# Sampled attention: the context product one head at a time

## What was changed

The context product is made head by head: 32 value features are the weights and the 32 columns of the same head move through, into the 32 partitions of that head. A pair thus takes 32 small matmuls instead of 8 of 128 by 128, and only the wanted blocks are made. The result of a pair takes half of each of the two PSUM banks, and pairs alternate between the halves, so the product waits for the copy of two pairs ago and no longer for that of the pair before; one semaphore increment is added on TensorE after the waits. ScalarE copies a pair out with one instruction over 128 partitions instead of four over 32.

```diff
--- before.py
+++ after.py
@@ -756,7 +756,7 @@
         Wk, Wv, bk, bv = (k["weights"][n] for n in ("xWk", "xWv", "xbk", "xbv"))
         ip = Interpolation(m, U, WQ, 2, 64, m.ps("small", [P, 512]))
         ps_kv, ps_s = lead.open(ctx), m.ps("s", [P, 2, 512])
-        ps_at, ps_av = m.ps("at", [P, KC, P]), m.ps("av", [P, 2, KC, P])
+        ps_at, ps_av = m.ps("at", [P, KC, P]), m.ps("av", [P, 2, 512])
 
         c_in = m.count("c_in", 16)
         q_in, q_spread = m.count("q_in", 16), m.count("q_spread")
@@ -954,12 +954,15 @@
             def context(t, j):
                 pe.wait_ge(at_cp.sem, at_cp.at(t.r, j + 1))
                 pe.wait_ge(v_cp.sem, v_cp.at(t.r, j + 1))
-                pe.wait_ge(av_cp.sem, av_cp.at(t.r, j))
-                for u in range(U):
-                    b, g = u % 2, u // 2
-                    rows = slice(b * 64, b * 64 + W)
-                    mm = nc.tensor.matmul(ps_av[:, b, g, :], V[t.p][rows, j, g * P:(g + 1) * P], AT[rows, g, :],
-                                          start=True, stop=True)
+                pe.wait_ge(av_cp.sem, av_cp.at(t.r, j - 1))
+                m.settle(pe)
+                for g in range(KC):
+                    for b in range(2):
+                        rows, to = slice(b * 64, b * 64 + W), (j % 2 * KC + g) * L
+                        for hq in range(HQ):
+                            one = slice(hq * HD, (hq + 1) * HD)
+                            mm = nc.tensor.matmul(ps_av[one, b, to:to + L], V[t.p][rows, j, g * P + hq * HD:g * P + (hq + 1) * HD],
+                                                  AT[rows, g, hq * L:(hq + 1) * L], start=True, stop=True)
                 mm.then_inc(av_ps.sem, 1)
 
             def group(t, last):
@@ -1039,13 +1042,9 @@
                 act.wait_ge(av_ps.sem, av_ps.at(t.r, j + 1))
                 if j == 0:
                     act.wait_ge(c_out[t.p].sem, c_out[t.p].at(t.i, 0))
-                for hq in range(HQ):
-                    rows = slice(hq * HD, (hq + 1) * HD)
-
-                    mm = nc.scalar.activation(
-                        cT[t.p][rows].rearrange("p c (q b) -> p b c q", b=BG)[:, 2 * j:2 * j + 2],
-                        ps_av[rows, :, :, hq * L:(hq + 1) * L], ACT.Copy)
-                mm.then_inc(av_cp.sem, 1)
+                half = slice(j % 2 * KC * L, (j % 2 + 1) * KC * L)
+                nc.scalar.activation(cT[t.p][:].rearrange("p c (q b) -> p b c q", b=BG)[:, 2 * j:2 * j + 2],
+                                     ps_av[:, :, half].rearrange("p b (c q) -> p b c q", c=KC), ACT.Copy).then_inc(av_cp.sem, 1)
                 if j == PAIRS - 1:
                     act.wait_ge(av_cp.sem, av_cp.at(t.r, PAIRS))
                     act.dma_start(a["c_scr"][bass.ds(t.r, 1)].rearrange("o p k t -> (o p) k t"), cT[t.p][:]).then_inc(c_out[t.p].sem, 16)
```

## The computation

```python
K, V = k @ Wk.T + bk, v @ Wv.T + bv           # k = v = context, 257 x 512 per sequence
Qp = layernorm(x) @ Wq.T + bq
off = Qp @ Woff.T + boff                      # 16 heads x 5 offsets per query
loc_x = mod(ref + off + loc, length - 1)
ix = ((loc_x / 256 * 2 - 1 + 1) * 257 - 1) / 2
i0 = floor(ix); i1 = i0 + 1; w1 = ix - i0; w0 = 1 - w1
sk = 0.5 * (w0 * gather(Kh, i0) + w1 * gather(Kh, i1))
sv = 0.5 * (w0 * gather(Vh, i0) + w1 * gather(Vh, i1))
attn = softmax(einsum('bhqd,bhqkd->bhqk', Qh / sqrt(32), sk))
ctx = einsum('bhqk,bhqkd->bhqd', attn, sv)    # 16 heads of 32 features
y = ctx @ Wo.T + bo
```

## Where the time went without the edit

| what | us |
|---|---|
| median of 3 runs | 1140.51 (1135.56 to 1141.27) |
| the profiled execution's own time | 1136.24 |
| its span in the trace | 1134.3 |
| TensorE busy, matmuls | 1004.2 (89%), 7772 records |
| TensorE busy, weight loads | 732.6 (65%) |
| VectorE busy | 749.9 (66%) |
| ScalarE busy | 442.6 (39%) |
| GpSimd busy | 255.1 (22%) |

### Profiler output for the unedited kernel

One profiled execution on the slowest core, in us unless ns is written; L12 is line 12 of the kernel. 1 busy time (PEld: TensorE's weight loads), 2 busy tenths in 40 slices (PEclk: granted clock), 3 DMA queues, 4 the chain that ended last, 5 costly groups with the idle time before them and its releaser, 6 DMA issues. The chain is left out here.

```text
span 1134.3 us, 21819 instructions
## 1 busy us (share of the span) xinstructions
PE 1004.2 (89%) x7772; PEld 732.6 (65%) x7772; DVE 749.9 (66%) x1668; ACT 442.6 (39%) x954; POOL 255.1 (22%) x317
## 2 busy tenths in 40 slices
PE   5996599999999877799999999999999967947997
PEld 4885255555565546487877869696877847744543
DVE  4565267777767764578887879887887868441332
ACT  1121125666665752253444434252444424210110
POOL 0434736566555322000000000000000000012553
PEclk9998799999999968899999999999999978856999
DMA  4381300121110110000101010010100122154541
GB/s 147 112 325 70 117 31 32 65 62 62 44 37 1 57 56 22 32 7 1 56 2 57 2 53 5 1 57 2 56 1 20 41 100 84 71 222 177 174 154 39
DMA packets 27799, 75.25 MB, mean 66 GB/s; under 512 B 4606, under 2 KB 9150, under 8 KB 25664
## 3 DMA queue, kind: packets, MB, share of 16 engines
q1 hardware_dynamic: 20256, 53.12, 13.1%
q0 software_dynamic: 5152, 12.59, 3.5%
q10 hardware_dynamic: 2304, 8.39, 1.8%
HBM read 56.79 MB, written 22.81 MB: 70 GB/s over the span
## 5 line engine op out<-in xcount | busy, mean ns | idle before, releaser
L1045 ACT ACTIVATE aw_cT<-aw_psum_av 32x256 f32<-32x256 f32 x128 | 80.2, 627 | 33.2 <-PE aw_psum_av L961 32.1
L2215 PE MATMUL ex_psum_y<-ex_We,ex_gT 128*128 x184 | 84.7, 605 | 0.0
L587 POOL TENSOR_TENSOR aw_wtent<-aw_tent,aw_e 128x800 f32<-128x800 f32 x32 | 49.4, 1544 | 126.0 <-DVE aw_e L583 124.3
L1397 POOL COPY fw_x<-fw_x 128x1024 f32<-128x1024 f32 x4 | 4.2, 1039 | 302.2 <-DMA xh_scr<-fw_x 302.2
L1700 PE MATMUL fw_psum_front<-all_even,all_aWq 128*128 128x256 f32 x256 | 63.3, 397 | 7.0 <-PEq L250 7.0
L1700 PE MATMUL fw_psum_front<-all_even,all_aWk 128*128 128x256 f32 x256 | 60.4, 380 | 0.0
L1700 PE MATMUL fw_psum_front<-all_even,all_aWv 128*128 128x256 f32 x256 | 59.9, 382 | 0.0
L473 PE MATMUL pj_psum_q<-pj_hT,pj_Wq 128*128 128x256 f32 x256 | 59.0, 390 | 0.0
L1700 PEld LDWEIGHTS fw_psum_front<-all_even,all_aWq 128*128 128x128 f32 x256 | 49.4, 198 | 14.6 <-issue 7.5
L930 PE MATMUL ld_psum_kv<-all_xWv,aw_c 128*128 128x512 f32 x128 | 58.8, 602 | 0.0
L930 PE MATMUL ld_psum_kv<-all_xWv,all_even 128*128 128x512 f32 x128 | 58.5, 602 | 0.0
(11 more groups left out here) (287 smaller groups left out, 2266.6 us busy)
## 6 DMA issues: line engine op xcount, KB each, us to landing
ex_We<-expert SPq DMA_DIRECT2D x1, 8192.0 KB, 22.8
aw_craw<-ctx SPq DMA_DIRECT2D x8, 704.0 KB, 4.7
pj_x<-x_tok SPq DMA_DIRECT2D x8, 512.0 KB, 3.9
q_scr<-pj_QT ACTq DMA_DIRECT2D x8, 512.0 KB, 2.9
aw_Qr<-q_scr SPq DMA_DIRECT2D x8, 512.0 KB, 3.3
c_scr<-aw_cT ACTq DMA_DIRECT2D x8, 512.0 KB, 3.5
all_wide<-c_scr SPq DMA_DIRECT2D x8, 512.0 KB, 4.6
all_wide<-x_lb SPq DMA_DIRECT2D x8, 512.0 KB, 5.4
```

Of the source, the lines that this page charges most:

```text
L587: return eng.tensor_tensor(self.wtent[:], self.tent[r][:], bc(self.e[:].rearrange("p u k -> p (u k)"), 2, self.wr), ALU.mult)
L1045: mm = nc.scalar.activation(cT[t.p][rows].rearrange("p c (q b) -> p b c q", b=BG)[:, 2 * j:2 * j + 2], ps_av[rows, :, :, hq * L:(hq + 1) * ...
L2215: mm = nc.tensor.matmul(ps_y[:, r % 2, :], gT[r % 2][:, c, :], We[:, bass.ds(which, 1), c, :].rearrange("p o d -> p (o d)"), start=(c == 0 ...
```

## Measured

Slower: a run takes 1.6% more time than it did.

The change made the kernel slower: 1155.49 us median (1153.63 to 1157.50) against 1140.76 us (1135.56 to 1141.27), a ratio of 1.0156 with a 95% interval of 1.0129 to 1.0182. The profiled execution took 1154.99 us with a span of 1153.2 us, against 1134.3 us before.

A forecast was written before the change was run, and what follows sets the result against it. TensorE was taken to set the pace of the window attention; 11 us from context blocks plus 4 us in the tail minus 1 us for semaphores gave 14 us less, so 1126 us, range 1117 to 1136.

The forecast's parts named there:

- the sum: Whole kernel: 11 us from context blocks plus 4 us in the tail minus 1 us for semaphores, 14 us less.
- the added semaphore step of each pair: Window attention on TensorE: one more semaphore step per pair costs perhaps 1 us in all.
- That TensorE sets the pace, so that its time passes on: Window attention, 150 to 400 us: TensorE busy 242.8 of 250 us, so time saved there passes nearly whole into the span.
- A context block falls from 1.09 to 0.70 us, 11 us in all: Context product on TensorE: 64 small records replace 16, saving 0.39 us on each of 28 full-rate pairs, 11 us.
- The tail gains 4 us, 1.9 us at each of two places where ScalarE's four copies lie on the path: After 400 us: one copy replaces four ahead of the lead-in's deviation and ahead of the last store, together 4 us.
- The strongest way to lose, small records at 17 ns or more because their weight loads don't overlap: Context product: 64 records hold TensorE 1.1 to 1.4 us a pair, kernel 1138 to 1147 us; chance of slower 0.04.
- The clock, which the forecast took as fixed at 0.99: Window attention, 150 to 400 us: TensorE's granted clock given as 0.99, with no term for a change.

## Looking back

### Why the prediction was wrong

The main cause of the slowdown is the supply of TensorE's instructions. The change raises the matmuls in TensorE's loop over two groups from 416 to 608, and a matmul is four records in the trace (two weight loads, two matmuls). The loop body of before was run again without one instruction packet in a pass; the new one brings 11 packets of 16 KB in every pass, and TensorE stands idle for 20.2 us of the stage with nothing but issue named, 3.8 and 3.4 us of it at the two jumps back and the rest mostly in the middle of blocks of small matmuls. The step that failed is the sum: against its gains it set only 1 us, for the added semaphore step of each pair; it had no term for the supply of the code and took the clock as fixed. The stops and the lower clock cost 20.2 and 13.5 us.

**That TensorE sets the pace, so that its time passes on:** right, and for that reason the stalls passed on too.

**A context block falls from 1.09 to 0.70 us, 11 us in all:** right. It measured 0.68 us. The main part, up to the last group, can be added up from the timelines. From TensorE's first matmul of the stage to the first block of the last group it took 270.4 us before (125.42 to 395.79) and 293.2 us after (126.59 to 419.79), 22.8 us more. Read from the start of a block to the start of the next, less the idle time, the context blocks took 31.0 us before and 20.0 after, 11.0 less: the forecast gain. The other blocks, whose matmuls are the same, took 13.5 us more, 11.5 of it in the value matmuls (114.9 to 126.4 us). The stalls are 20.2 us. 20.2 + 13.5 - 11.0 is 22.7 of the 22.8 us, so the gain was there, hidden under three times its size.

**The tail gains 4 us, 1.9 us at each of two places where ScalarE's four copies lie on the path:** the sign was right, one place of two came out, and the total was larger for other reasons. From the first block of the last group to the first matmul of the next stage it took 36.1 us before (395.79 to 431.89) and 29.4 us after (419.79 to 449.15), 6.7 us less. The copy ahead of the last store gave 1.9 us, as forecast. At the other place, ahead of the deviation that the output's normalisation needs, only 0.4 us came (5.96 to 5.53 us from the context block to the deviation), since VectorE's statistics now end last there. Not foreseen were 1.2 us at the last context block (2.12 us to the start of its copy before, 0.93 after, both at half the clock) and 3.2 us ahead of both places, 2.4 of them between two context blocks, where the four copies had held up the copy to `AT`.

Main part and tail together are 16.1 us more, of 18.9 us between the two profiled spans; the stage also began 1.2 us later, and the rest falls behind it.

**The strongest way to lose, small records at 17 ns or more because their weight loads don't overlap:** did not happen. 64 records took 0.68 us, 11 ns each. It named the right engine and the wrong resource, and its reach, up to 1147 us, was short of the 1155.49 us measured.

**The clock, which the forecast took as fixed at 0.99:** it fell to 0.95 from 150 to 400 us, in stretches behind stops: in the 7 us around the end of the stop of 3.83 us it was 0.57 on average, between the two levels of 1.2 and 2.4 GHz, and four value matmuls took 5.90 us instead of 3.70. The 13.5 us by which the unchanged blocks grew came this way. That the stops brought the clock down is read from their order in the trace (each of the seven falls from 150 to 400 us stands directly behind a stop of 1.58 to 3.83 us) and from the kernel before with its loop written out, which had no such stops and a clock of 0.99. It is not shown by itself: in the changed kernel with larger scores matmuls 0.7 us of stalls were left, and the clock still averaged 0.96 over the same stretch.

The Trainium skill says in "Runtime: NRT & Kernel Launch", section "Instruction fetch mechanics", that TensorE's store holds 2048 instructions and is refilled in blocks of 16 KiB, 256 instructions each. The packets of 16 KB agree, and so does the distance of 252 records between stops. It also says that a taken branch whose target is outside the current two-page window forces a fetch before execution can go on. The stops of 3.8 and 3.4 us at the jumps agree. But a body of some 1,700 instructions, more than six such blocks, was jumped back into with no packet in a pass, and one of some 1,900, below 2048, brought nine packets in every pass: here the measurement decides. The same section takes the fetch for hidden behind the pace of issue; the runs here differ, as 64 small matmul records with their 64 weight loads pass in 0.68 us and the stream breaks off in the middle of them.

What shows the cause:

- With the scores made by fewer, larger matmuls the loop body of the changed kernel was again 416 matmuls long. With every part of the change in place the stalls fell from 20.2 to 0.7 us, and the kernel was 28 us faster than the kernel before with the same scores (1154.17 against 1182.25 us). This excludes the small tiles of the context product, the added semaphore step, the later wait and the single copy as sufficient causes of the stalls. The small scores blocks went with the length, so this run alone does not tell the two apart.
- With only one pair of four in the new form (464 matmuls in the body) the kernel was already 1.4% slower, with two pairs 1.9%, with all four 1.6%; the stalls were 12.2, 24.0 and 20.2 us. The loss sets in with the length of the loop body, at a step between 416 and 464 matmuls, and does not grow in step with the number of new blocks.
- In the changed kernel two stops inside blocks, one behind 41 of 64 context records and one behind 27 of 64 scores records, are 252 matmul and weight-load records apart in each of the two later passes, and most context blocks run through in 0.68 us. The stops go by the count of instructions, in pieces of some 256, and each stop of more than 0.8 us ends 2.1 to 3.0 us after a packet of 16 KB on TensorE's instruction queue.
- With TensorE's loop written out the kernel before took as long as with it (ratio 0.9997), though all its code was now fetched. With the loop written out the changed kernel took 1142.17 us, 1.6% slower became 0.4%, with 9.1 us of stalls. So missing reuse is harmless to the blocks of before; it takes the jump back or dense small blocks to make time of it.

What stays open: in the profiled execution of the written-out changed kernel the stage is 3.2 us shorter than before (126.11 to 429.40 against 125.42 to 431.89), while the median of that kernel is 4.5 us above the kernel before. The profiled execution, at 1137.22 us, was the fastest of its ten, so what the others lost is not seen. How much of the lost clock the stops caused is not shown, as said above. No run had all the small blocks of the changed kernel and a body short enough to be held. The exact length at which a body stops staying in the store was not narrowed further than the step named above, and whether it depends on where the body starts was not tried.

### What to carry to other kernels

Where a loop on TensorE has a body of some 1,700 instructions, count instructions as a resource before splitting matmuls: here, with one pair of four in the new form, 192 more records in the body cost 17 us, where the eight blocks they split could save 3 us. Look at the instruction queue of the DMA view in a window of one later pass: no packets means that the loop is still held. If TensorE stops inside blocks with nothing but issue named, count the records from one such stop to the next; an equal distance points at the code. A split into smaller matmuls paid here only with a body that stays held; where the code has to be fetched, the stops fell in small blocks that stand close behind other small blocks.

### What the runs showed of the hardware

A float32 matmul of 44 rows, 32 weight columns and 32 moving columns costs the stream 21 ns (32 in 0.68 us), the same as one of 128 rows, 32 weight columns and 20 moving columns. With 128 weight columns and 20 moving columns it costs 213 ns (8 in 1.70 us), so that one wide matmul cost more than twice the four narrow ones it replaced. The clock fell to its lower level behind seven stops of TensorE of 1.58 to 3.83 us: in the 2 us from 176 us, just behind a stop of 2.23 us, the granted clock was 0.50. Behind stops of 0.86, 1.14 and 1.63 us it stayed up. It also fell without such stops: in the kernel before with the wide scores matmuls TensorE was busy for all of the 250 us from 150 to 400, and the mean clock was 0.92, with 0.50 in the 4 us from 216. TensorE's code came in packets of 16 KB, one for some 256 instructions. A jump back to a body of some 1,700 instructions needed no packet in a pass, and one to a body of some 1,900 needed nine and 2.7 to 3.0 us of idle time at the jump.
